# One-hot columns gathered with each message row, in place of one-hots made per pair

### Which function is being tuned?

```python
h = jnp.concatenate([x[row], x[col]], axis=-1)        # row = src, col = dst
msgs = jax.nn.silu(h @ W1.T + b1) @ W2.T + b2
agg = jax.ops.segment_sum(msgs, row, num_segments=n_nodes)
cnt = jax.ops.segment_sum(jnp.ones((row.shape[0], 1), x.dtype), row, num_segments=n_nodes)
agg = agg / (cnt + 1e-08)
gi, gh = agg @ w_ih.T + b_ih, x @ w_hh.T + b_hh
...
r, z = sigmoid(i_r + h_r), sigmoid(i_z + h_z)
n = jnp.tanh(i_n + r * h_n)
x_new = (1.0 - z) * n + z * x
gnn = gamma * (x_new - mu) / jnp.sqrt(var + 1e-05) + beta
out = _layernorm(x + gnn)
```

### Which lines change?

A message row becomes 2 x 768 numbers and 128 more: the one-hot of its node. DVE writes those 128 in the edge stage, where it wrote one index. In the node stage the one-hot of a slot comes with its row by the gather, which now reaches 126 partitions, not 128; because empty slots move nothing, ACT first copies zeros over the one-hot part of the buffer. DVE's `one_hot` is gone. The counts go into partitions 126 and 127 of the same buffer. The branch for more than one level of slots is adapted too and is left out here.

```diff
-LOC = G3
-HALF = G3 + 4
-ROW = 2 * HALF
+HALF = G3
+HOT = 2 * G3
+ROW = HOT + P
...
+        zeros = sb("zeros", [P, 2, P])
...
-        oh = sb("oh", [P, QU, 2, P], f32r)
...
             def load_counts(q, u):
                 need(sp, S["n_sg1"], q - QU + 1)
-                sp.dma_start(oh[SLOTS:P, u, :, :].bitcast(f32),
+                sp.dma_start(mg[SLOTS:P, u, :, HOT:ROW].bitcast(f32),
...
-            node_turns(sp, ((store_y, -8), (load_counts, 3), (load_x, 3), (load_rows, 2)), first=-4, last=8)
+            node_turns(sp, ((store_y, -8), (load_counts, 4), (load_x, 3), (load_rows, 2)), first=-4, last=8)
...
                 def copy_rows(q, u):
                     if u % 2 == 0 and not summed:
-                        need(pool, S["n_oh"], q - QU + 2)
+                        if not isinstance(q, int) or q >= QU:
+                            for v in range(4):
+                                pool.wait_ge(got_m[2 * u + v], 16 * nth(q, u))
...
                 def gather_rows(q, u):
...
+                    need(pool, S["n_clear"], q - QU + 1)
...
-                            gather(to, rows_now[:, 2 * u + h:2 * u + h + 1], messages, got_m[2 * u + h], last_row)
+                            gather(mg[0:SLOTS, u, h, :].bitcast(f32), rows_now[0:SLOTS, 2 * u + h:2 * u + h + 1], messages, got_m[2 * u + h], last_row)
...
+            def clear_one_hots(q, u):
+                if not isinstance(q, int) or q >= QU:
+                    for h in range(2):
+                        act.wait_ge(S[f"n_sg{h}"], q - QU + 1)
+                    nc.scalar.activation(mg[0:SLOTS, u, :, HOT:ROW], zeros[0:SLOTS, :, :], ACT.Copy).then_inc(S["n_clear"], 1)
...
-            node_turns(act, ((tanh, -1), (gates0, 0), (mean_scale, 1), (x_hi, 2), (gates1, 0), (last_norm, -7), (squares, -4)), first=-2, last=7)
+            node_turns(act, ((tanh, -1), (gates0, 0), (mean_scale, 1), (x_hi, 2), (gates1, 0), (last_norm, -7), (squares, -4), (clear_one_hots, 5)), first=-2, last=7)
...
             def edge_local(g, u):
                 need(dve, e_stored[u % EU], 16 * quad(g, u))
-                nc.vector.tensor_copy(msg[:, u % EU, LOC:LOC + 1], locf[:, bass.ds(slot(g, u), 1)]).then_inc(e_loc, 1)
+                nc.vector.tensor_scalar(msg[:, u % EU, HOT:ROW], iota1[:, :], locf[:, bass.ds(slot(g, u), 1)], None,
+                                        ALU.is_equal).then_inc(e_loc, 1)
...
-            def one_hot(q, u):
-                for h in range(2):
-                    need(dve, S[f"n_sg{h}"], q - QU + 1)
-                    dve.wait_ge(got_m[2 * u + h], 16 * (nth(q, u) + 1))
-                    last = nc.vector.tensor_scalar(oh[0:SLOTS, u, h, :], iota1[0:SLOTS, :],
-                                                   mg[0:SLOTS, u, h, LOC:LOC + 1].bitcast(f32),
-                                                   slot_used[0:SLOTS, bass.ds(q * 2 + h, 1)], ALU.is_equal, ALU.mult)
-                last.then_inc(S["n_oh"], 1)
...
             node_turns(dve, ((gated_h, -1), (aggregate1, -2), (n_input, -1), (shift, -7), (var_eps2, -5), (var_eps1, -2), (residual, -4), (minus_mean, -4),
-                             (subtract_n, -1), (z_diff, -1), (x_new, -1), (one_hot, 2), (scale_gamma, -3), (stats1, -1)),
+                             (subtract_n, -1), (z_diff, -1), (x_new, -1), (scale_gamma, -3), (stats1, -1)),
                        first=-2, last=7)
...
             def segment_sum(q, u):
-                pe.wait_ge(S["n_oh"], q + 1)
-                pe.wait_ge(got_c[u], 16 * (nth(q, u) + 1))
                 need(pe, S["n_npre"], q - 1)
                 for h in range(2):
-                    segment_products(h, pn[u % 2], oh[:, u, h, :], mg[:, u, h, :]).then_inc(S[f"n_sg{h}"], 1)
+                    pe.wait_ge(got_c[u], 16 * (nth(q, u) + 1))
+                    pe.wait_ge(got_m[2 * u + h], 16 * (nth(q, u) + 1))
+                    segment_products(h, pn[u % 2], mg[:, u, h, HOT:ROW], mg[:, u, h, :]).then_inc(S[f"n_sg{h}"], 1)
```

More of the change, by code:

```diff
@@ L121, in gnn_layer @@
         slot_bits, slot_parts = sb("slot_bits", [P, 3, BLOCKS], i32, until=early), sb("slot_parts", [P, 4, BLOCKS], until=early)
+        oh_level = sb("oh_level", [P, P], f32r, until=early)
         eh, el = (sb(n, [P, 2, 2 * KC, SPAN], f32r, until=early) for n in ("eh", "el"))
@@ L125, in gnn_layer @@
         xsrc, xdst = (sb(n, [P, XE, D], until=early) for n in ("xsrc", "xdst"))
+        near = sb("near", [P, 2, SPAN], fp16, until=early)
+        same = sb("same", [P, P], fp16, until=early)
         silh, sill = (sb(n, [P, 2, KC, SPAN], f32r, until=early) for n in ("silh", "sill"))
@@ L135, in gnn_layer @@
         row_of = sb("row_of", [P, TILES], i32, until=early)
-        near = sb("near", [P, 2, SPAN], fp16, until=early)
-        same = sb("same", [P, P], fp16, until=early)
         picked = sb("picked", [P, BLOCKS], fp16, until=early)
@@ L192, in gnn_layer @@
         tab_ready, rc_step, rc_ready = sem("tab_ready"), sem("rc_step"), sem("rc_ready")
-        node_const, mg_zero = sem("node_const"), sem("mg_zero")
+        node_const, mg_zero, zeros_ready = sem("node_const"), sem("mg_zero"), sem("zeros_ready")
         lv_top, lv_row, lv_ready = sem("lv_top"), sem("lv_row"), sem("lv_ready")
@@ L202, in gnn_layer @@
         got_x, got_xt, got_m, n_stored = sems("got_x", QU), sems("got_xt", QU), sems("got_m", 2 * QU), sems("n_stored", QU)
-        names = ("n_oh n_sg0 n_sg1 n_sc0 n_sc1 n_g0 n_g1 n_mm n_rz0 n_rz1 n_rhn n_npre n_tanh n_diff n_xb n_zd n_xn"
+        names = ("n_clear n_sg0 n_sg1 n_sc0 n_sc1 n_g0 n_g1 n_mm n_rz0 n_rz1 n_rhn n_npre n_tanh n_diff n_xb n_zd n_xn"
                  " n_xh n_xl n_s1 n_a1 n_v1 n_r1 n_tg n_u n_nm2 n_sq2 n_v2 n_r2 n_nmr n_y").split()
@@ L382, in _ @@
             sp.wait_ge(cn_put, 16 * len(CHUNKS))
-            sp.wait_ge(tab_ready, 1)
-            node_turns(sp, ((store_y, -8), (load_counts, 3), (load_x, 3), (load_rows, 2)), first=-4, last=8)
+            sp.wait_ge(mg_zero, 2 * QU)
+            node_turns(sp, ((store_y, -8), (load_counts, 4), (load_x, 3), (load_rows, 2)), first=-4, last=8)
             for s in range(QU):
@@ L445, in _ @@
             nc.gpsimd.memset(halves[:, :], -0.5).then_inc(node_const, 1)
+            nc.gpsimd.memset(zeros[:, :, :], 0.0).then_inc(zeros_ready, 1)
             pool.wait_ge(st_put, 16)
@@ L488, in gather_rows @@
                         pool.wait_ge(idx_now, N_PLACED + duo(q, u))
+                    need(pool, S["n_clear"], q - QU + 1)
+                    if summed:
+                        pool.wait_ge(got_c[u], 16 * (nth(q, u) + 1))
                     for h in range(2):
@@ L545, in _ @@
                 pool.wait_ge(v_done, 1)
-                pool.wait_ge(tab_ready, 2)
                 node_stage(True)
@@ L675, in squares @@
                 last.then_inc(S["n_sq2"], 1)
+            def clear_one_hots(q, u):
[3 more added lines that the diff above has]
+                    nc.scalar.activation(mg[0:SLOTS, u, :, HOT:ROW], zeros[0:SLOTS, :, :], ACT.Copy).then_inc(S["n_clear"], 1)
+            act.wait_ge(zeros_ready, 1)
             act.wait_ge(rc_ready, 1)
-            node_turns(act, ((tanh, -1), (gates0, 0), (mean_scale, 1), (x_hi, 2), (gates1, 0), (last_norm, -7), (squares, -4)), first=-2, last=7)
+            node_turns(act, ((tanh, -1), (gates0, 0), (mean_scale, 1), (x_hi, 2), (gates1, 0), (last_norm, -7), (squares, -4), (clear_one_hots, 5)), first=-2, last=7)
         @block.vector
@@ L841, in bias_step @@
                     dve.wait_ge(rb_mm, 1)
-                    nc.vector.memset(msg[:, :, LOC:HALF].bitcast(f32), 0.0).then_inc(node_const, 1)
-                    nc.vector.memset(msg[:, :, HALF + G3:ROW].bitcast(f32), 0.0).then_inc(node_const, 1)
                     nc.vector.tensor_tensor(bias_gate[:, 0:2 * D], bias_gate[:, 0:2 * D], total[:, 0, 0:2 * D], ALU.add)\
@@ L853, in bias_step @@
                 if n == QUAD + 3:
-                    dve.wait_ge(node_const, 3)
+                    dve.wait_ge(node_const, 1)
                     dve.wait_ge(rb_step, 6)
@@ L902, in _ @@
                 dve.wait_ge(v_zero, 1)
-                nc.vector.tensor_copy(put[:, LOC:LOC + 1], cst[:, C_PART:C_PART + 1]).then_inc(v_zero, 1)
+                nc.vector.tensor_copy(put[:, HOT:ROW], ident).then_inc(v_zero, 1)
                 dve.wait_ge(v_cn, 1)
@@ L944, in _ @@
                         dve.wait_ge(v_got, n * 16 + 16)
-                        nc.vector.tensor_scalar(oh[:, 0, 0, :], iota1[:, :], mg[:, 0, 0, LOC:LOC + 1].bitcast(f32),
-                                                slot_used[:, bass.ds(b, 1)], ALU.is_equal, ALU.mult)\
-                            .then_inc(v_one, 1)
+                        nc.vector.tensor_scalar(oh_level[:, :], mg[:, 0, 0, HOT:ROW].bitcast(f32),
+                                                slot_used[:, bass.ds(b, 1)], None, ALU.mult).then_inc(v_one, 1)
                         dve.wait_ge(v_sum, n + 2)
@@ L960, in _ @@
```

(18 more changed lines are left out.)

### What did one profiled run look like?

How to read it: one execution, slowest core, us unless ns; L and a number is a source line. 1 busy time by engine, 2 the same in 40 slices (tenths; PEclk the granted TensorE clock), 3 DMA queues, 4 the chain that set the end, 5 groups by cost and what they waited for, 6 DMA issues and landing times.

```text
span 2447.4 us, 48951 instructions
## 1 busy us (share of the span) xinstructions
PE 2195.2 (90%) x10620; PEld 1673.3 (68%) x10620; DVE 2006.7 (82%) x6515; ACT 1544.5 (63%) x3158; POOL 1732.7 (71%) x1824
## 2 busy tenths in 40 slices
PE   5888888888988898969999999999999999999995
PEld 3777777776777777757666666666767666677664
DVE  5766676666666776649999999999999999999998
ACT  2434444443443443447888888888888887888887
POOL 4655565565555666547888888888888888888885
PEclk9999999999999999989999999999999999999998
DMA  4565665565665665565766667666667776677764
GB/s 135 201 210 205 209 217 203 203 210 202 209 212 193 214 228 202 218 234 185 239 229 233 228 234 232 224 229 231 231 224 232 233 229 217 234 240 233 231 222 139
DMA packets 206647, 528.22 MB, mean 216 GB/s; under 512 B 58696, under 2 KB 67680, under 8 KB 206608
## 3 DMA queue, kind: packets, MB, share of 16 engines
q1 hardware_dynamic: 124168, 320.62, 37.2%
q0 software_dynamic: 81600, 206.79, 26.4%
q10 hardware_dynamic: 840, 0.40, 0.1%
HBM read 475.46 MB, written 207.08 MB: 279 GB/s over the span
## 4 chain that ended last, share of the span: by engine, by line
PE 22%; DVE 21%; issue 19%; DMA 15%; POOL 9%; another core or an unknown queue 8%; ACT 3%; DVEq 1%; POOLq 1%; SPq 0%; ACTq 0%
PE banks L1065 20%; DMA mg<-messages,rows_now 13%; POOL mg L389 4%; DVE tg L1007 3%; DVE st L1043 3%; DVE uu L1018 3%; PE banks L1081 2%; DVE diff L990 2%; DVE oh L969 2%; DVE zd L995 2%; POOL xb L510 1%; DVE msg L767 1%; DMA slot_table<-row_now,place_now 1%; ACT silh L574 1%
## 5 line engine op out<-in xcount | busy, mean ns | idle before, releaser
L1065 PE MATMUL banks<-whh,xts 128*128 128x512 f32 (+1 forms) x1568 | 561.9, 486 | 0.0
L389 POOL DMA_INDIRECT mg<-messages,rows_now x392 | 449.7, 1147 | 94.7 <-issue 86.6
L389 POOL DMA_INDIRECT xsrc<-in_x,src_now x196 | 192.8, 984 | 299.6 <-PE banks L1081 171.9
L1065 PE MATMUL banks<-mg,oh 128*128 128x512 f32 (+1 forms) x1568 | 322.6, 348 | 76.6 <-DVE npre L984 48.4
L1065 PEld LDWEIGHTS banks<-mg,oh 128*128 128x128 f32 x1568 | 253.4, 189 | 181.5 <-issue 127.5
L1065 PEld LDWEIGHTS banks<-whh,xts 128*128 128x128 f32 x1568 | 269.4, 190 | 152.1 <-issue 141.7
L582 ACT ACTIVATE msg<-banks 128x512 fp32r<-128x512 f32 (+1 forms) x392 | 187.3, 492 | 291.4 <-PE banks L1065 136.2
L1065 PE MATMUL banks<-wsh,silh 128*128 128x512 f32 (+1 forms) x784 | 280.5, 358 | 90.1 <-DVE msg L767 87.3
L652 ACT ACTIVATE banks<-banks,rcount 128x768 f32<-128x768 f32 x392 | 326.5, 871 | 30.1 <-PE banks L1065 17.9
L767 DVE TENSOR_TENSOR msg<-banks,msg 128x512 fp32r<-128x512 f32 (+1 forms) x392 | 202.5, 551 | 114.3 <-ACT msg L582 92.2
L1065 PE MATMUL banks<-wsl,silh 128*128 128x512 f32 (+1 forms) x784 | 274.3, 350 | 0.0
(11 more groups left out here) (139 smaller groups left out, 5504.0 us busy)
## 6 DMA issues: line engine op xcount, KB each, us to landing
messages<-msg SPq DMA_DIRECT2D x196, 772.0 KB
xts<-in_xt SPq DMA_DIRECT2D x196, 256.0 KB
xs<-in_x SPq DMA_DIRECT2D x196, 256.0 KB
out_y<-yy SPq DMA_DIRECT2D x196, 256.0 KB
near<-tile_blocks SPq DMA_DIRECT2D x49, 128.0 KB
mg<-messages,rows_now POOLq DMA_INDIRECT x392
xsrc<-in_x,src_now POOLq DMA_INDIRECT x196
xdst<-in_x,dst_now POOLq DMA_INDIRECT x196
```

Of the source, the lines that this page charges most:

```text
L389: nc.gpsimd.indirect_dma_start(out=dst_tile, out_offset=None, in_=rows, in_offset=bass.IndirectOffsetOnAxis(ap=table, axis=0), bounds_chec ...
L1065: return nc.tensor.matmul(out_, lhsT, rhs, start=start, stop=stop, skip_group_check=skip)
```

### What were the times without the change?

| | before |
|---|---|
| time, median of 3 | 2442.68 us (2441.78 to 2455.28) |
| the profiled execution: time, span | 2449.12 us, 2447.4 us |
| busy: PE, DVE, ACT, POOL | 90%, 82%, 63%, 71% |
| mean granted PE clock | 0.972 |
| HBM read, written | 475.46 MB, 207.08 MB |

### Faster or slower?

New time over old: 1.1115, so slower.

The changed kernel takes 2725.5 us (median of 10, 2701.5 to 2740.7) against 2449.3 us (median of 10, 2441.8 to 2463.7): a ratio of 1.1115, 95% interval 1.1068 to 1.1161. It is 11% slower, and the forecast was 2% faster. Ratios and their intervals compare fast executions alone, while a median may take in slower ones, so the quotient of two medians can differ from the ratio by up to 0.7%.

The account below looks back on a forecast made before the run. The prediction took DVE and PE to bound the node stage together, with PE the limit after the change. From 2443 us it took 55 us gain and added 6 us for the edge stage: 2394 us, range 2365 to 2432 us.

Parts of the forecast that it names:

- In the node stage two engines stand side by side at the limit: Node stage: DVE busy 191.9 and PE 191.4 of 200 us, a pair taking 6.82 us.
- PE becomes the limit at about 6.54 us: Node stage: PE, idle 0.28 us per pair, cannot follow DVE's 6.0 us; gain some 55 us, not 135.
- The gathered rows grow ... and the gather may land later; I count nothing there.: Node stage gather: rows grow from 6176 to 6656 bytes at DMA share 0.69; only PE waits; nothing counted.
- The rival: Node stage gather too late for PE, 0.3 us per pair; edge loses 39 us: 2486 us; slower by over 1%: 0.07.
- ScalarE's zeros, "about 0.42 us": Node stage: ACT's zeros of 126 x 256 fall into its 1.06 us per pair of waiting ahead of tanh.
- The edge stage, +0.20 us per tile of which 6 us show: Edge stage: index of 0.147 us becomes one-hot of about 0.344 us; DVE idle hides most of 39 us.

### Why was the prediction wrong?

**The main cause.** The change narrows the gather from 128 to 126 partitions, and that made the transfer of the message rows, and the loads of x that share the DMA engines with it, the limit of the node stage. With the gather put back to 128 partitions, and all else of the change kept, the kernel took 2426.3 us instead of 2725.5. The narrow gather alone, put into the kernel before, cost 6.7%; with the longer rows, 10.6%. The mechanism has two parts. The packets become longer: a row of 6656 bytes takes 363 ns in the mean at 126 partitions and 288 ns at 128; why is not shown. And they come where there was no room: only 64 of 126 slots are used in the mean, filled from 0 up, so that the rows land in the low half of the partitions and come over about half of the engines. At the start of the node stage eight row packets are in flight at a time with 128 partitions and seven with 126. With the same 126 partitions but the table of slots read back in another order, so that the used slots spread over all partitions, 13 are in flight, and the changed kernel took 2465.4 us, level with before, though its packets took 389 ns. Whether it is the engines or the side of the low partitions that fills is not parted, as the spread relieves both.

**"In the node stage two engines stand side by side at the limit", DVE and PE.** Incomplete. There was a third: with nothing but the slots spread, the kernel before fell to 2411.1 us. A mean DMA share of 0.69 hid it. If eight engines carry the rows, as eight in flight say, each has 16 of 278 ns and 24 packets of x of 101 ns, 6.9 us, in a pair of 6.80 us. The hint was in the trace of before: in the chain of waits that ended last the gather's landing of 8 to 10 us stood with 21.6% of the time from 1600 to 2300 us, and with 45.2% from 1800 to 1840 us.

**"PE becomes the limit at about 6.54 us"**, from a pair's 6.82 us less PE's idle 0.28. The step failed: freed of DVE's one-hots, the kernel ran into its DMA traffic and took 8.14 us per pair. With 128 partitions it took 6.73 us per pair; only with the slots spread as well did PE become the limit, at 6.42 us per pair and 2372.6 us for the kernel, so PE's own size in the sum was nearly right.

**"The gathered rows grow ... and the gather may land later; I count nothing there."** This is the term that failed: DMA was put at nothing on the strength of a mean share of 0.69, and the node stage took 8.14 us per pair, not 6.54. The longer rows alone cost 14 us on the kernel before. The narrowing to 126 partitions, which the sum did not mention, cost 174 us there, and together they cost 261 us (2711.2 less 2449.8), more than their sum. The gather was expected to have slack since only PE waits for it; it had, PE waited 3.8 us for it in 700, and the load of x, on the same engines, was what came late: ScalarE's wait for it went from 2.8 to 169.7 us in 700 us.

**The rival** was that the gather, held by ScalarE's zeros and with its longer rows, lands too late for PE, 2486 us. It looked at the right stream, but the gather was not what came late for PE, and it had neither the cause nor the size.

**ScalarE's zeros, "about 0.42 us", falling into its wait ahead of tanh.** Right: 0.405 us each. With the gather at 128 partitions and the slots spread, all the waits of the change in place and one more, PE was busy 199.1 of 200 us, so nothing was lost by them.

**The edge stage, +0.20 us per tile of which 6 us show.** The operation was sized well: the one-hot takes 0.316 us where the index took 0.147, +0.17 us. That 6 us show is not borne out. The node stage began at 1080.0 us before and 1088.1 us after, but in the other kernels here at 1073.7 to 1090.0 us with the old edge stage or only its rows longer, and at 1068.9 to 1081.5 us with the changed one, so an effect of this size does not stand out.

The Trainium skill, "DMA: Bandwidth & Descriptors", section "Why a DMA increments its semaphore by 16 and not by 1", says that a transfer takes the largest number of engines up to 16 that divides the slowest dimension of both its sides. By that a gather over 126 partitions would use 14 engines with nine rows each, and the seven row packets in flight at the start of the stage agree. The same page, in "The descriptor swizzle", says that at 128 partitions each engine writes one port, with partitions 0 to 63 on half of the engines. The eight row packets in flight at 128 partitions agree with that. By the first rule 112 partitions use 16 engines as 128 do, yet they took 2569.9 us against 2426.3, so the number of engines does not decide alone. If the other shapes lose the match of engine and port, which is argued here and not shown, packets would meet at a port; that would agree with the changed kernel's row packets of 326 to 329 ns in the median at 112 and 126 partitions, where 253 ns was usual. No run here shows engines or ports by number.

### What carries over to other kernels?

Before a change narrows, widens or shifts the partitions of a DMA, ask how its packets fall on the DMA engines; two partitions that carry nothing are the difference between 2426.3 and 2725.5 us here. Read the mean DMA share together with where the data lie: if the used rows sit in a part of the partitions, half of the engines, or the way into half of the partitions, can be full at a share of 0.7, and late loads that nobody touched are the sign. When an engine is relieved, check the limit behind it with packet time times packets per engine, as one would for a compute engine; here a reordered table of slots alone brought the kernel before from 2451.1 to 2411.1 us, more than the moved one-hots with 128 partitions did (2426.3 us).

### What did the runs show of the hardware that was not expected?

Packets of one and the same size take longer by the shape of their transfer: in the changed kernel a gathered row of 6656 bytes takes 253 ns in the median at 128 partitions, 329 at 126, 326 at 112 and 458 at 64, and the untouched x packets of 2048 bytes rise with it, from 100 to 112, 110 and 128 ns in the mean. At 64 partitions the records point to the way into the low partitions: at the start of the node stage, with no other traffic, 16 in flight at 518 ns started 139 rows in 4.5 us, and at 128 partitions 8 in flight at 253 ns started 144. With 126 partitions the median there is 253 ns too, and beside the traffic of x it rises to 329 ns; what these packets meet is not shown. They also grow as more engines carry rows at once: from 288 to 328 ns in the mean at 128 partitions, and from 363 to 389 at 126, when the slots are spread.

Empty slots count as read. Each is out of bounds, moves nothing into its partition and shows as a packet of 4 bytes and 9 ns in the median, but the HBM traffic of the changed kernel with 128 and with 112 partitions is by the profile:

```profile
HBM read 499.54 MB, written 219.12 MB: 297 GB/s over the span
```

```profile
HBM read 457.80 MB, written 219.12 MB: 264 GB/s over the span
```

The 41.74 MB between them are 392 gathers x 16 rows x 6656 bytes = 41.75 MB, and those 16 slots are always empty. With 64 partitions it read 332.56 MB, less than with 128 by 392 x 64 rows. Whether these bytes cost time is not shown.

At 126 partitions POOL's queue has 87872 packets, at 128 it has 81600: two rows fewer in each of 392 gathers, and yet 16 packets more. At 112 it is 16 fewer, one for each row. Why 126 makes more stays open.
